# A guard column in each quantizer block in place of the scale step

### What is the reference?

```python
def fp4_quant_dequant(x):                      # blocks of 16 along the last dim
    scale = jnp.maximum(jnp.max(jnp.abs(xb), axis=-1, keepdims=True) / 6.0, 1e-12)
    xn = xb / scale
    idx = jnp.searchsorted(_MID, jnp.abs(xn))
    return _GRID[idx] * jnp.sign(xn) * scale   # _GRID = 0, .5, 1, 1.5, 2, 3, 4, 6

def ffn(x, w_gate, w_up, w_down):              # fp4_linear quantizes both operands
    h = silu(fp4_linear(x, w_gate)) * fp4_linear(x, w_up)
    return fp4_linear(h, w_down)

x = x + 0.5 * ffn(layernorm(x), ...)
x = x + attention(layernorm(x), ...)           # causal, 16 heads of 8, one shared k and v
x = x + 0.5 * ffn(layernorm(x), ...)
```

### Which lines change?

x hat and h get a 17th column in each block of 16. GpSimd fills these columns once, at the start, with 6e-12. The maximum of a block is taken over all 17 columns, the other steps read and write 16. The scale step of x and h goes; the reciprocal is that of the maximum, the factor of "norm" is six times as large, and "back" multiplies by a sixth and the maximum in one instruction. The weights keep their scale step. In the second FFN the first part of silu goes through the buffer of "norm" instead of that of h.

```diff
-        xn, xv, xm, xt, xq = (sb(f"x_{n}", [P, 2 * QT, C]) for n in ("hat", "norm", "mag", "round", "quant"))
+        xn = sb("x_hat", [P, 2 * QT, XB, BLK + 1])
+        xv, xm, xt, xq = (sb(f"x_{n}", [P, 2 * QT, C]) for n in ("norm", "mag", "round", "quant"))
...
+        h = sb("h_raw", [P, 2 * QT, HB, BLK + 1])
...
+            nc.gpsimd.memset(xn[:, :, :, BLK:], 6.0 * TINY)
+            nc.gpsimd.memset(h[:, :, :, BLK:], 6.0 * TINY).then_inc(s_guard, 1)
             nc.gpsimd.memset(mask_row[:, :], 0.0)
...
-            def quantize(step, src, v, m, t, dst, amax, scale, rec, done, nth, quantized, scaled=True):
+            def quantize(step, src, v, m, t, dst, amax, scale, rec, done, nth, quantized, scaled=True, guarded=None):
                 if step != "amax":
                     before = QSTEPS[-1] if step == "back" else QSTEPS[QSTEPS.index(step) - 1]
+                    if guarded is not None and step == "rec":
+                        before = "amax"
                     dve.wait_ge(done[before], nth)
+                least = DOWN if guarded is None else 6.0 * DOWN
                 if step == "amax":
-                    last = nc.vector.tensor_reduce(amax, src, AX.X, ALU.max, apply_absolute_value=True)
+                    last = nc.vector.tensor_reduce(amax, src if guarded is None else guarded, AX.X, ALU.max, apply_absolute_value=True)
                 elif step == "scale":
                     last = nc.vector.tensor_scalar(scale, amax, SIXTH, TINY, ALU.mult, ALU.max)
                 elif step == "rec":
-                    last = nc.vector.reciprocal(rec, scale)
+                    last = nc.vector.reciprocal(rec, scale if guarded is None else amax)
                 elif step == "norm":
...
-                    last = nc.vector.scalar_tensor_tensor(v, src, DOWN, each(rec, src), ALU.mult, ALU.mult)
+                    last = nc.vector.scalar_tensor_tensor(v, src, least, each(rec, src), ALU.mult, ALU.mult)
...
+                elif guarded is None:
+                    last = nc.vector.tensor_tensor(dst, t, each(scale, t), ALU.mult)
                 else:
-                    last = nc.vector.tensor_tensor(dst, t, each(scale, t), ALU.mult)
+                    last = nc.vector.scalar_tensor_tensor(dst, t, SIXTH, each(amax, t), ALU.mult, ALU.mult)
...
-            side_by_side(("x", 5, ("amax", "scale", "rec", "norm")))
+            side_by_side(("x", 5, ("amax", "rec", "norm")))
...
-            side_by_side(("x", 5, ("add", "take", "back")), ("h", 6, ("amax", "scale", "rec", "norm", "add", "take")))
+            side_by_side(("x", 5, ("add", "take", "back")), ("h", 6, ("amax", "rec", "norm", "add", "take")))
...
-            side_by_side(("h", 7, ("amax", "scale", "rec", "norm")), ("h", 8, ("amax", "scale", "rec", "norm")))
+            side_by_side(("h", 7, ("amax", "rec", "norm")), ("h", 8, ("amax", "rec", "norm")))
```

More of the change, by code:

```diff
@@ L147, in macaron_kernel @@
         shift = sb("shift", [P, 3, QT])
-        xn, xv, xm, xt, xq = (sb(f"x_{n}", [P, 2 * QT, C]) for n in ("hat", "norm", "mag", "round", "quant"))
-        x_amax, x_scale, x_rec = (sb(f"x_{n}", [P, 2 * QT * XB]) for n in ("amax", "scale", "rec"))
+        xn = sb("x_hat", [P, 2 * QT, XB, BLK + 1])
+        xv, xm, xt, xq = (sb(f"x_{n}", [P, 2 * QT, C]) for n in ("norm", "mag", "round", "quant"))
+        x_amax, x_rec = (sb(f"x_{n}", [P, 2 * QT * XB]) for n in ("amax", "rec"))
         xqT = sb("xqT", [P, 2 * QT, P])
-        silu, h, hv, hm, ht = (sb(f"h_{n}", [P, 2 * QT, I]) for n in ("silu", "raw", "norm", "mag", "round"))
-        h_amax, h_scale, h_rec = (sb(f"h_{n}", [P, 2 * QT * HB]) for n in ("amax", "scale", "rec"))
+        h = sb("h_raw", [P, 2 * QT, HB, BLK + 1])
+        silu, hv, hm, ht = (sb(f"h_{n}", [P, 2 * QT, I]) for n in ("silu", "norm", "mag", "round"))
+        h_amax, h_rec = (sb(f"h_{n}", [P, 2 * QT * HB]) for n in ("amax", "rec"))
         hq = sb("hq", [P, 2 * QT, IPAD])
@@ L241, in macaron_kernel @@
         s_x, s_wgu, s_wdn, s_wa, s_out = sem("x_loaded"), sem("w_gate_up_loaded"), sem("w_down_loaded"), sem("attn_weights_loaded"), sem("stored")
+        s_guard = sem("least_magnitudes_set")
         s_zero, s_ident, s_const, s_pads = sem("consts_zeroed"), sem("identity_ready"), sem("consts_ready"), sem("w_pads_zeroed")
@@ L244, in macaron_kernel @@
         QSTEPS = ("amax", "scale", "rec", "norm", "abs", "add", "take")
-        s_ws, s_xs, s_hs = ({n: sem(f"{of}_{n}_done") for n in QSTEPS} for of in "wxh")
+        s_ws, s_xs, s_hs = ({n: sem(f"{of}_{n}_done") for n in QSTEPS if of == "w" or n != "scale"} for of in "wxh")
         s_wq, s_xq, s_hq = sem("w_quantized"), sem("x_quantized"), sem("h_quantized")
@@ L357, in normalize @@
                 for t in tiles:
-                    last = nc.scalar.activation(to(t), X[:, t, :], ACT.Identity, bias=shift[:, sub, t:t + 1], scale=rstd[:, sub, t:t + 1])
+                    last = nc.scalar.activation(to(t), blk(X[:, t, :]), ACT.Identity, bias=shift[:, sub, t:t + 1], scale=rstd[:, sub, t:t + 1])
                 return last
@@ L455, in _ @@
             magnitudes_w(0, slice(0, 2 * IPAD))
-            normalize(0, lambda t: xn[:, t, :]).then_inc(s_xn, UNITS)
+            normalize(0, lambda t: xn[:, t, :, 0:BLK]).then_inc(s_xn, UNITS)
             fold()
@@ L588, in quantize @@
                 elif step == "rec":
-                    last = nc.vector.reciprocal(rec, scale)
+                    last = nc.vector.reciprocal(rec, scale if guarded is None else amax)
                 elif step == "norm":
                     if not scaled:
-                        nc.vector.scalar_tensor_tensor(m, src, -DOWN, each(rec, src), ALU.mult, ALU.mult)
-                    last = nc.vector.scalar_tensor_tensor(v, src, DOWN, each(rec, src), ALU.mult, ALU.mult)
+                        nc.vector.scalar_tensor_tensor(m, src, -least, each(rec, src), ALU.mult, ALU.mult)
+                    last = nc.vector.scalar_tensor_tensor(v, src, least, each(rec, src), ALU.mult, ALU.mult)
                 elif step == "abs":
@@ L613, in quantize_x @@
                     dve.wait_ge(s_xn, c + 1)
-                quantize(step, *(blk(flat(a[:, some, :])) for a in (xn, xv, xm, xt, xq)), *(a[:, few] for a in (x_amax, x_scale, x_rec)),
-                         s_xs, c + 1, s_xq, scaled=c < UNITS)
+                hats = xn[:, some, :, :].rearrange("p t b e -> p (t b) e")
+                quantize(step, hats[:, :, 0:BLK], *(blk(flat(a[:, some, :])) for a in (xv, xm, xt, xq)), x_amax[:, few], None, x_rec[:, few],
+                         s_xs, c + 1, s_xq, scaled=c < UNITS, guarded=hats)
             def quantize_h(step, c):
@@ L621, in quantize_h @@
                     dve.wait_ge(s_h, c + 1)
-                quantize(step, *(blk(of[:, n, cols]) for of in (h, hv, hm, ht, hq)), *(of[:, few] for of in (h_amax, h_scale, h_rec)),
-                         s_hs, c + 1, s_hq)
+                quantize(step, h[:, n, a:b, 0:BLK], *(blk(of[:, n, cols]) for of in (hv, hm, ht, hq)), h_amax[:, few], None, h_rec[:, few],
+                         s_hs, c + 1, s_hq, guarded=h[:, n, a:b, :])
             def x_hat(n):
@@ L628, in x_hat @@
                 dve.wait_ge(s_rstd, g + 1)
-                nc.vector.tensor_scalar(xn[:, n, :], X[:, t, :], mv[:, 2, t, 0:1], rstd[:, 2, t:t + 1], ALU.subtract, ALU.mult).then_inc(s_xn, 1)
+                nc.vector.tensor_scalar(xn[:, n, :, 0:BLK], blk(X[:, t, :]), mv[:, 2, t, 0:1], rstd[:, 2, t:t + 1], ALU.subtract, ALU.mult).then_inc(s_xn, 1)
             def attn_x_hat(p):
@@ L643, in gate_up @@
                 dve.wait_ge(s_silu, n + 1)
-                nc.vector.tensor_tensor(h[:, n, cols], up_ps(n)[:, cols], silu[:, n, cols], ALU.mult).then_inc(s_h, 1)
+                nc.vector.tensor_tensor(h[:, n, a:b, 0:BLK], blk(up_ps(n)[:, cols]), blk(silu[:, n, cols]), ALU.mult).then_inc(s_h, 1)
             def gate_sigmoid(n):
                 dve.wait_ge(s_silu, n + 1)
-                nc.vector.scalar_tensor_tensor(h[:, n, :], silu[:, n, :], 1.0, gate_ps(n), ALU.add, ALU.mult).then_inc(s_gs, 1)
+                nc.vector.scalar_tensor_tensor(hv[:, n, :], silu[:, n, :], 1.0, gate_ps(n), ALU.add, ALU.mult).then_inc(s_gs, 1)
             def up_gate_sigmoid(n):
@@ L652, in up_gate_sigmoid @@
                 dve.wait_ge(s_gs, n - QT + 1)
-                nc.vector.scalar_tensor_tensor(h[:, n, :], h[:, n, :], 0.5, up_ps(n), ALU.mult, ALU.mult).then_inc(s_h, 1)
+                nc.vector.scalar_tensor_tensor(h[:, n, :, 0:BLK], blk(hv[:, n, :]), 0.5, blk(up_ps(n)), ALU.mult, ALU.mult).then_inc(s_h, 1)
             def ffn_residual(n):
@@ L752, in _ @@
             dve.wait_ge(s_pads, 1)
+            dve.wait_ge(s_guard, 1)
             dve.wait_ge(s_wgu, 32)
@@ L770, in _ @@
             quantize_w("back", 0)
-            quantize_x("scale", 0)
             quantize_x("amax", 1)
             quantize_x("rec", 0)
-            quantize_x("scale", 1)
             quantize_x("norm", 0)
```

(12 more changed lines are left out.)

### Where does the old version spend its time?

One profiled execution on the slowest core, in us unless ns is written; L12 is line 12 of the kernel. 1 busy time (PEld: TensorE's weight loads), 2 busy tenths in 40 slices (PEclk: granted clock), 3 DMA queues, 4 the chain that ended last, 5 costly groups with the idle time before them and its releaser, 6 DMA issues.

```text
span 121.0 us, 2375 instructions; the slowest of 8 cores (118.7 to 121.0 us)
## 1 busy us (share of the span) xinstructions
PE 95.0 (78%) x597; PEld 51.0 (42%) x597; DVE 90.9 (75%) x271; ACT 61.3 (51%) x129; POOL 13.4 (11%) x27
## 2 busy tenths in 40 slices
PE   0394199987897969967789999697898895898692
PEld 0130143553562846744464536342234223653441
DVE  4039898796989377899786969698876986686950
ACT  3100814516262656794696734557888764514230
POOL 6504950000002002000000000010100020100000
PEclk9999756999999999999999999999999999999999
DMA  1899300000000000000000000000000000010001
GB/s 24 175 211 183 63 0 3 0 0 0 0 3 0 5 3 0 5 0 3 3 0 5 0 1 1 3 5 1 4 0 0 0 5 3 1 43 0 0 3 40
DMA packets 3739, 2.41 MB, mean 20 GB/s; under 512 B 656, under 2 KB 3728, under 8 KB 3728
## 3 DMA queue, kind: packets, MB, share of 16 engines
q1 hardware_dynamic: 3200, 2.02, 8.8%
q10 hardware_dynamic: 528, 0.26, 0.8%
HBM read 0.94 MB, written 0.26 MB: 10 GB/s over the span
## 4 chain that ended last, share of the span: by engine, by line
PE 49%; DVE 17%; issue 13%; ACT 8%; DMA 7%; SPq 1%; DVEq 1%; POOL 1%; POOLq 1%; ACTq 0%
PE PS L931 8%; PE PS L1081 7%; DMA w_raw<-w_gate_up 5%; DVE nmax L710 4%; PE PS L1065 4%; PE PS L954 4%; PE PS L1069 3%; PE PS L955 3%; PE PS L1041 3%; PE PS L1002 2%; ACT PR L434 2%; PE PS L964 2%; PE PS L970 2%; PE PS L1103 1%; PE PS L1094 1%
## 5 line engine op out<-in xcount | busy, mean ns | idle before, releaser
L931 PE MATMUL PS<-ident_bf 128*128 128x512 bf16 x85 | 24.6, 436 | 5.6 <-POOL ident_bf L334 4.9
L710 DVE TENSOR_REDUCE nmax<-PS 128x1 f32<-128x512 f32 (+3 forms) x44 | 25.6, 633 | 4.4 <-PE PS L1041 3.3
L434 ACT ACTIVATE PR<-PS 128x512 f32<-128x512 f32 x40 | 21.7, 596 | 9.3 <-PE PS L1065 7.2
L931 PEld LDWEIGHTS PS<-ident_bf 128*128 128x128 bf16 x85 | 8.8, 108 | 16.6 <-issue 10.9
L321 POOL TENSOR_TENSOR rstd<-var,minus_half 128x1 f32<-128x1 f32 (+2 forms) x7 | 5.0, 709 | 90.5 <-DVE var L568 90.5
L1081 PE MATMUL PS<-PR,V 128*32 128x512 f32 x80 | 10.5, 604 | 0.0
L418 ACT CAST Q<-PS 48x512 bf16<-48x512 f32 x16 | 8.9, 582 | 1.0 <-PE PS L1002 0.8
L1065 PE MATMUL PS<-Q,K 114*128 114x512 bf16 x24 | 7.5, 378 | 1.7 <-DMA Q<-n_part 0.8
L1041 PE MATMUL PS<-K,Q 112*128 112x384 bf16 (+1 forms) x32 | 8.8, 297 | 0.0
L954 PE MATMUL PS<-wT,xqT 128*128 128x352 f32 x16 | 6.4, 483 | 1.9 <-ACT xqT L386 1.8
L1040 PE MATMUL PS<-K,Q 112*128 112x128 bf16 x32 | 7.0, 220 | 0.0
(11 more groups left out here) (134 smaller groups left out, 174.7 us busy)
## 6 DMA issues: line engine op xcount, KB each, us to landing
Q<-mask_row SPq DMA_DIRECT2D x1, 1024.0 KB, 10.0
w_raw<-w_gate_up SPq DMA_DIRECT2D x1, 320.0 KB, 4.9
X<-x ACTq DMA_DIRECT2D x1, 256.0 KB, 6.5
out<-X SPq DMA_DIRECT2D x4, 64.0 KB, 1.6
w_raw<-w_down SPq DMA_DIRECT2D x1, 176.0 KB, 6.5
Q<-n_part SPq DMA_DIRECT2D x8, 4.0 KB, 1.7
wproj<-wc_proj SPq DMA_DIRECT2D x1, 64.0 KB, 5.8
w_raw<-w_gate_up SPq DMA_DIRECT2D x1, 32.0 KB, 6.3
```

The source lines that it names most:

```text
L434: nc.scalar.activation(PR[:, u % PR_SLOTS, hg, :], PS[:, st_bank(at), :], ACT.Exp, scale=SCALE).then_inc(s_exp, 1)
L710: nc.vector.tensor_reduce(nmax[:, qt, h0:h0 + heads], scores, AX.X, ALU.max, negate=True).then_inc(s_smr, 1)
L931: nc.tensor.matmul(PS[:, bank, :].rearrange("p (n c) -> p n c", c=P), ident_bf[:, :], ident_bf[:, :].unsqueeze(1).to_broadcast([P, 4, P]), ...
```

### How fast was the old version?

| | |
|---|---|
| time, median of 3 runs | 122.21 us (122.15 to 122.27) |
| profiled execution: its own time | 123.14 us |
| its span on the slowest core (3) | 121.0 us |
| spans of the 8 cores | 118.7 to 121.0 us |
| TensorE busy | 95.0 us, 78% |
| VectorE busy | 90.9 us, 75%, 271 instructions |
| ScalarE busy | 61.3 us, 51% |
| GpSimd busy | 13.4 us, 11% |

### What happened to the run time?

Run time went down by 0.83%.

The kernel after the change takes 121.47 us (median of 16 runs) against 122.39 us for the kernel before (16 runs beside it): ratio 0.9917, 95% interval 0.9892 to 0.9941, so 0.6% to 1.1% faster, about 1.0 us. Medians are of all executions, while ratios leave out the few in which the cores of a die ran slower, so a ratio is not exactly the quotient of two medians. The profiled execution took 121.95 us (before: 123.14), with spans of 117.5 to 120.1 us on the 8 cores (before: 118.7 to 121.0). VectorE's busy time fell from 90.9 to 89.4 us, its instructions from 271 to 256.

The account below looks back on a forecast made before the run. VectorE was taken to bound the last FFN, matmuls and exponentials the attention. Terms 0.27 + 0.17 + 0.10 - 0.05 = 0.49 us less gave 121.7 us, range 121.2 to 122.3 in 8 of 10 cases.

Parts of the forecast that it names:

- The scale ahead of the last x block's reciprocal, 0.27 us: Last FFN, fifth x block: VectorE's steps stand one behind another, so removing the scale before the reciprocal saves 0.27 us.
- The scale of the h chain of tile 6, 0.17 us: Last FFN, sixth h chain: the reciprocal moves up into the removed scale's place, saving 0.17 us.
- nothing for the last pair of h chains: Last FFN, last two h chains: none of 0.29 us counted, as the last transposes queue behind keep-warm matmuls until 116.83 us.
- The first FFN, 0.10 us: First FFN, pair of scales taking 0.36 us: most falls ahead of waits for TensorE's results, so 0.10 us saved.
- The attention and the stages around it, 0: Attention stage and around it: matmuls and exponentials set the pace, removed scales lie in VectorE's slack, so 0 saved.
- The guard column, 0.05 us: Block maxima: reading 17 elements for 16 adds about 0.05 us over the chains that count.
- The fills, hidden by the wait for the weights: Start, GpSimd: two fills delay the identity and first keep-warm matmuls by 0.2 to 0.4 us, hidden by weight loading.
- the strongest way to the other side: First FFN: late identity makes the granted clock rise later, giving 122.6 us; slower by over 0.2% had chance 0.10.

### Why the prediction's number held, and which of its reasons did not

The prediction said 121.7 us (121.2 to 122.3) and faster; the kernel takes 121.47 us. The direction and the main mechanism, removed work on VectorE's chain, are right. But the forecast gain was 0.49 us, and the measured one is 1.20 us of core 3's trace and about 1.0 us of time: two terms were too small, one by 0.25 us and one, put at 0, by 0.49 us. Most of the second is a gain that nobody aimed at, so luck. That the time still lies in the range is owed to the range's width; it helped that the sum starts from 122.21 us, the median of 3 executions, where that of 16 is 122.39.

**The main cause, as measured.** The change is worth 1.20 us of core 3's trace from the first FFN's h transposes on, and 1.0 us of time. The larger part, 0.74 us, is the work of the removed scale steps: that is the difference between the kernel before and the kernel after when each is given a few idle waits that hide VectorE's gaps (86.34 and 85.60 us from the first FFN's h transposes to the end). The rest, 0.46 us, is an accident of place. At every 128th record of VectorE's stream (59, 187, 315, 443) the next instruction starts some 0.35 us late, and whether that costs time depends on which instruction stands there. Before, two of them stood on the way to the second and the last attention tile's residual. The change removed 11 scale steps and their waits ahead of the last one and added one wait, and so moved the gap from the normalization of the last attention tile to a residual that nothing urgent waits for, but put another one, number 187, on a score maximum. Adding 3 waits that wait for nothing to the kernel before, and nothing else, made it 0.65% faster (ratio 0.9935, 0.9906 to 0.9964). Adding 21 to the kernel after put the gap back on that normalization: the way from the normalized x (x hat) of tile 6 to that of tile 7 grew by 0.37 us, and the way from the attention's x transposes to the last residual grew by 0.44 us.

**The scale ahead of the last x block's reciprocal, 0.27 us.** Right in kind, a little large. The reciprocal does come 0.27 us sooner behind the maximum (0.40 us for 0.67). But from the last x hat to up times silu (the h of tile 6) the stretch went from 2.24 to 2.03 us, so 0.21 us. The product of up and silu starts 0.27 us behind the step ahead of it (106.04 to 106.31 us), where it was 0.20 us (107.57 to 107.77): VectorE has caught up with TensorE's up product, which ends 0.18 us ahead of that start, where it was 0.37 us.

**The scale of the h chain of tile 6, 0.17 us, and nothing for the last pair of h chains because keep-warm matmuls, whose results nobody reads, stand before the last transposes.** This is one of the two terms that were mis-sized. Together they are worth 0.42 us (11.02 to 10.60 us up to the last residual). The prediction read that the matmuls end at 116.83 us and stopped there. But VectorE's last product ended at 116.84 us (116.25 + 0.59) and the last two transposes, which take it, started at 116.98 us: the end waited for VectorE, and the matmuls were merely as late. After the change the product is ready at 114.91 us and the transposes start at 115.13 us: now the keep-warm matmuls are the later ones. Measured from up times silu (107.77 and 106.31 us) the product comes 0.47 us earlier and the transposes 0.39 us, so only 0.08 us was lost to the matmuls. That the keep-warm matmuls bind is thus right after the change and not before it. With the scale step put back in the last x chain and the last three h chains alone, the kernel's run from the attention's x transposes to the last residual grew by 0.62 us, where the prediction's terms for these steps were 0.44 us.

**The first FFN, 0.10 us.** The prediction counted this for the pair of h scales behind the first h transposes. From these transposes to the attention's x transposes the kernel takes 6.38 us for 6.46, so 0.08 us. What the steps ahead of them are worth isn't shown: there the landing of the weights and the clock differ between cores by more.

**The attention and the stages around it, 0: matmuls and exponentials set the pace, and the removed steps lie in VectorE's slack.** This step failed, as the term leaves out what a step does by its place in the stream. Of what the removed work is worth there it was nearly right: 0.05 us up to x hat of tile 6, and 0.05 us given back up to that of tile 7, where with the gaps hidden the kernel after takes 6.79 us and the kernel before 6.74. But 0.44 us of the gain showed up in that stage (0.15 us up to x hat of tile 4 and 0.29 us between tiles 6 and 7), since gaps moved. The profile before had the sign of it: two equal pairs of instructions, 0.36 us apart at 92.36 us and 0.71 us apart at 100.97 us, the second with an idle time that is put down to an instruction which had ended long before.

**The guard column, 0.05 us.** A maximum over 374 elements takes 0.53 us where 352 took 0.51, and one over 136 takes 0.30 for 0.29. The last step keeps its 0.52 us although it multiplies twice, and rows of 17 slow no other step by more than 0.01 us. With the scale steps back in the last four chains, and the maximum still over 17 columns, the way from the last x hat to the last residual takes 13.30 us, for 13.25 before (medians of 8 cores): 0.05 us. The term was right for these chains. The Trainium skill ("VectorE: DVE Perf Modes", the section on the TRN2 errata) says that a VectorE instruction that reads SBUF pays a fixed extra cost per instruction and not a constant factor; the rows agree: the removed scale steps took 0.17 us both for 8 and for 22 elements, while 22 more elements in a maximum add 0.02 us.

**The fills, hidden by the wait for the weights; and the strongest way to the other side, a clock that rises late.** The fills took 0.20 and 0.43 us, more than the 0.10 us read for one like them, and the first matmul started 0.43 us later, a little over the upper estimate. It still cost nothing that was measured: with the fills issued after the identity the matmuls started at 4.90 us again and the ratio to the kernel before was 0.9925 (0.9888 to 0.9963), for 0.9917 of the change. Nor did the clock suffer: over the first 25 us the granted share was 0.93 on 2 of the 8 cores and 0.86 on the others before, and 0.93 on 4 after, with the fills early or late.

### What carries over to other kernels?

Before a removed or added instruction is priced by its own duration, look for equal pairs of instructions in the trace whose distance differs with no cause in the data: a gap that goes by the place in an engine's stream falls on another instruction with every one added or removed ahead of it. Here it gave 0.46 us where the removed work gave 0.74. A few idle waits at the stream's head, where the engine waits for its first data, test this in one run, and choose where the gaps fall. Ask the DMA queues for packets of instructions at these times. And where two things end within hundredths of a microsecond, check which of them the next instruction really waits for before one is called the bound.

### What did the runs show of the hardware?

- VectorE's stream shows a gap at records 59, 187, 315 and 443 (counted from 0, waits included), every 128, over the kernels before and after and those of the experiments, though other instructions stand there. Where it isn't hidden, the instruction starts 0.39 to 0.45 us after its wait has passed, where 45 ns is the median. It disappears where the engine still works on the instruction ahead or waits for another engine that long. The 21, 13 and 3 added waits moved the instructions and not the places.
- The gap goes with the fetch of instructions. In all seven traces, on all 8 cores, a packet of 8192 bytes, marked as instructions, starts on DMA queue 14 after each of these records: 0.19 to 0.97 us after the start of records 187, 315 and 443, 0.30 to 2.95 us after that of record 59. It goes with the place and not with the instruction: in the kernel before it starts 0.69 us after the start of the last attention tile's normalization, with 3 waits more 0.23 us ahead of it (core 3). Which part of the fetch holds the engine for 0.35 us stays open. The Trainium skill ("Runtime: NRT & Kernel Launch", section "Instruction fetch mechanics") says that an engine's instructions are refilled in blocks of 16 KiB, 256 instructions, at a cost that is mostly hidden. On VectorE these traces show 8192 bytes and 128 records, and two gaps that together cost 0.71 us of the kernel before; the measurement decides for this kernel.
- The change with 13 idle waits has the lowest median, 121.20 us, ratio 0.9902 (0.9871 to 0.9933), and the shortest stretch, 79.26 us for 79.48 of the change alone. By time the two can't be told apart (0.9917, 0.9892 to 0.9941).
